# 567 instead of 448 segments before the shared turns of a graph kernel's edge loop, and two chunks per turn in place of one

## What was changed

The boundary between the first and the later part moves from segment 448 to 567. A shared turn loads, keys and sums two chunks in place of one, so there are half as many shared turns for the same number of chunks plus spare ones. VectorE makes the two keys and one-hots at the end of its turn (behind the addition of the forward sums of the turn before), and TensorE sums them one turn later, at the place where it summed its one chunk; the two results are added to the totals one after the other, each behind a wait for the one before. The one-hots become four tiles of their own. The count of sources by block is laid over 96 and 32 partitions in place of 64 and 64. To make room, some small tables move into a tile that is unused at that time, and the second start row is built in the tile of the first. Left out of the diff below are those moves and the narrowed slices of the count.

```diff
--- before.py
+++ after.py
@@ -54,15 +54,21 @@
     return -(-most_chunks(ch) // P) * P
+def shared_chunks():
+
+    return -(-4 * MAX_SHARED // P) * P
+
+
 SEGS = -(-E // CH)
 HW = P // 2
 WINDOWS = -(-N // HW)
 SQ = 7
-EARLY_ROWS = 64
+EARLY_ROWS = 81
+TALLY_ROWS = 96
 EARLY_SEGS = SQ * EARLY_ROWS
 EA1 = EARLY_SEGS * CH
 EB = E - EA1
-EARLY_EP, LATE_EP = EA1 // EARLY_ROWS, EB // EARLY_ROWS
+EARLY_EP, LATE_EP = EA1 // TALLY_ROWS, EB // (P - TALLY_ROWS)
 BASE_B = EA1 + CHS
 TALLY_AFTER = 8
 MIN_TURNS = E // CH // BUFS, EB // CHS // BUFS
@@ -139,7 +145,7 @@
         h_dram = nc.dram_tensor("h_rows", (NB * P, C), FP32).ap()
         qp_dram = nc.dram_tensor("qp_rows", (NB * P, 2 * H), FP32).ap()
         bwd_dram = nc.dram_tensor("backward_rows", (E + 2 * CHS + 2 * CH, BW), FP32).ap()
-        NCT, NCS = table_chunks(CH), table_chunks(CHS)
+        NCT, NCS = table_chunks(CH), shared_chunks()
         tab_i = nc.dram_tensor("chunk_tables_i", (2, 2 * NCS), I32).ap()
         tab_f = nc.dram_tensor("chunk_tables_f", (1, 2 * NCS), FP32).ap()
@@ -160,12 +166,10 @@
         off_s, blk_s = (Z[0:1, spare_z + n * 2 * NCS:spare_z + (n + 1) * 2 * NCS].bitcast(I32) for n in range(2))
         less_first_s = Z[:, spare_z + 4 * NCS:spare_z + 6 * NCS]
         shared_at = spare_z + 6 * NCS
-        shared_rows = [Z[:, shared_at + u * TS * BW:shared_at + (u + 1) * TS * BW].rearrange("p (t w) -> p t w", t=TS) for u in range(2)]
-        shared_at += 2 * TS * BW
-        shared_hot = [Z[:, shared_at + u * CHS:shared_at + (u + 1) * CHS].rearrange("p (t w) -> p t w", t=TS) for u in range(2)]
-        shared_at += 2 * CHS
+        shared_rows = [Z[:, shared_at + u * TS * BW:shared_at + (u + 1) * TS * BW].rearrange("p (t w) -> p t w", t=TS) for u in range(4)]
+        shared_at += 4 * TS * BW
         jump = Z[:, shared_at:shared_at + NB1]
-        first = [sb(f"first{k}", [P, NB1]) for k in range(2)]
+        first = [YHF[:, (NB1 - 8) * P:(NB1 - 8) * P + NB1], sb("first1", [P, NB1])]
         loops = sb("loops", [P, 12], I32)
         flags = sb("flags", [P, 1], I32)
@@ -178,8 +182,8 @@
         lower_b = sb("lower_b", [P, P], BF16)
         upper_b = sb("upper_b", [P, P], BF16)
         valid = sb("valid", [P, 1])
-        thr, thr_h = sb("thr", [P, NT]), sb("thr_h", [P, NT])
-        below = [sb(f"below{k}", [P, NT]) for k in range(2)]
+        thr, thr_h = (YHF[:, NB1 * P - (n + 1) * NT:NB1 * P - n * NT] for n in range(2))
+        below = [YHF[:, NB1 * P - 3 * NT:NB1 * P - 2 * NT], sb("below1", [P, NT])]
         go = sem("waits_met")
         ea16_copied = sem("ea16_copied")
...
@@ -528,7 +532,7 @@
                 X, PQ, qp_dram, tables_in, qp_stored):
-    ch, CQ = CHS, table_chunks(CHS) // P
+    ch, CQ = CHS, shared_chunks() // P
     G = P // C
     rounds = [(b, min(G * G, NB - b)) for b in range(0, NB, G * G)]
@@ -577,7 +581,7 @@
         @block.vector
         def _(dve):
             link = chained(dve, vec)
-            nc.vector.tensor_scalar(below[:, 0:NB1], below[:, 0:NB1], float(EARLY_EP), 0.5, ALU.add, ALU.mult).then_inc(halved, 1)
+            nc.vector.tensor_scalar(below[:, 0:NB1], below[:, 0:NB1], float(LATE_EP), 0.5, ALU.add, ALU.mult).then_inc(halved, 1)
             nc.vector.memset(wh[:, :], 0.0).then_inc(blank, 1)
             nc.vector.memset(wn2_h[:, :], 0.0).then_inc(blank, 1)
             link(nc.vector.memset(bias_h[:, :], 0.0))
@@ -622,8 +626,8 @@
         @block.tensor
         def _(pe):
             pe.wait_ge(halved, 1)
-            nc.tensor.matmul(total_p[:, 0:NB1], ones[0:EARLY_ROWS, :], below[0:EARLY_ROWS, 0:NB1], start=True, stop=True)
-            nc.tensor.matmul(late_p[:, 0:NB1], ones[EARLY_ROWS:P, :], below[EARLY_ROWS:P, 0:NB1],
+            nc.tensor.matmul(total_p[:, 0:NB1], ones[0:TALLY_ROWS, :], below[0:TALLY_ROWS, 0:NB1], start=True, stop=True)
+            nc.tensor.matmul(late_p[:, 0:NB1], ones[TALLY_ROWS:P, :], below[TALLY_ROWS:P, 0:NB1],
                              start=True, stop=True).then_inc(totals, 1)
             nc.tensor.transpose(joined_p[0:H, 2 * P:2 * P + H + 1], wt["wf2"][:, :], ident[0:H + 1, 0:H + 1]).then_inc(wf2_turned, 1)
@@ -964,8 +968,8 @@
         tallied, src_in, late_end, floated = sem("tallied"), sem("src_in"), sem("late_end"), sem("floated")
         if tally is not None:
             space, thr, diff = tally
-            src_f, junk = space[:, 0:EARLY_EP], space[:, EARLY_EP:2 * EARLY_EP]
-            src_i = space[:, 2 * EARLY_EP:3 * EARLY_EP].bitcast(I32)
+            src_f, junk = space[:, 0:LATE_EP], space[:, LATE_EP:2 * LATE_EP]
+            src_i = space[:, 2 * LATE_EP:3 * LATE_EP].bitcast(I32)
         block = own.enter_context(nc.Block())
         @block.sync
...
@@ -1423,14 +1427,15 @@
              "loaded", "gathered", "keys_read", "ea_turned", "hot_s_ready", "hot_ready", "hot_turned", "turned_out",
              "hid_done", "relu_done", "fwd_done", "added", "idx_ready", "sent", "ranked", "rank_read"))
         vec, init, ea_set, spare_ready = sem("vec"), sem("init"), sem("ea_set"), sem("spare_ready")
-        crow_off, crow_blk, cless_first, crows, chot = shared
-        clo = two("clo", [P, TS])
+        crow_off, crow_blk, cless_first, crows = shared
+        clo = [own.enter_context(nc.sbuf_tensor(f"{tag}_clo{n}", [P, TS], FP32)) for n in range(4)]
+        chot = [own.enter_context(nc.sbuf_tensor(f"{tag}_chot{n}", [P, TS, P], FP32)) for n in range(4)]
         cloaded, clo_ready, chot_ready, csum_done, cadded = (sem2(n) for n in (
             "cloaded", "clo_ready", "chot_ready", "csum_done", "cadded"))
-        jump_row = own.enter_context(nc.sbuf_tensor(f"{tag}_jump_row", [1, T, NB], FP32))
+        begun, jump_set = sem("begun"), sem("jump_set")
         spare = two("spare", [P, T])
         begin_row = own.enter_context(nc.sbuf_tensor(f"{tag}_begin_row", [1, T, NB], FP32))
-        INIT = 8
+        INIT = 7
         block = own.enter_context(nc.Block())
         @block.sync
@@ -1448,12 +1453,13 @@
                 sp.dma_start(dsti[u][:, :], s_dst[bass.ds(off, CH)].rearrange("(p t) -> p t", t=T)).then_inc(loaded[u], 16)
                 sp.dma_start(ea[u][:, :, 0:EA], s_ea16[bass.ds(off, CH), :].rearrange("(p t) d -> p t d", t=T)).then_inc(loaded[u], 16)
             def load_sums(c, u):
-                off = sp.value_load(crow_off[0:1, bass.ds(2 * c + u, 1)], min_val=0, max_val=EA1)
                 if started(c):
                     sp.wait_ge(csum_done[u], c)
                     plain(sp, go)
-                sp.dma_start(crows[u].rearrange("p t w -> p (t w)"),
-                             bwd_dram[bass.ds(off, CHS), :].rearrange("(p t) w -> p (t w)", t=TS)).then_inc(cloaded[u], 16)
+                for h in range(2):
+                    off = sp.value_load(crow_off[0:1, bass.ds(4 * c + 2 * u + h, 1)], min_val=0, max_val=EA1)
+                    sp.dma_start(crows[2 * u + h].rearrange("p t w -> p (t w)"),
+                                 bwd_dram[bass.ds(off, CHS), :].rearrange("(p t) w -> p (t w)", t=TS)).then_inc(cloaded[u], 16)
             def early_sent(pairs):
                 for u in range(2):
@@ -1511,7 +1517,6 @@
             for u in range(2):
                 nc.vector.memset(ea[u][:, :, EA:EA + 1], 1.0).then_inc(ea_set, 1)
             nc.vector.tensor_copy(begin_row[:, :, :], first[0:1, 0:NB].unsqueeze(1).to_broadcast([1, T, NB])).then_inc(init, 1)
-            nc.vector.tensor_copy(jump_row[:, :, :], jump[0:1, 0:NB].unsqueeze(1).to_broadcast([1, T, NB])).then_inc(init, 1)
             for u in range(2):
                 nc.vector.memset(bwd[u][:, :, H:H + 1], 1.0).then_inc(init, 1)
                 nc.vector.memset(fwd[u][:, :, H:FW], 1.0).then_inc(init, 1)
@@ -1525,7 +1530,7 @@
                 lower = dve.value_load(row_lower[0:1, at], min_val=0, max_val=NB)
                 upper = dve.value_load(row_upper[0:1, at], min_val=0, max_val=NB)
                 if c is not None:
-                    dve.wait_ge(cadded[u], c + 1)
+                    dve.wait_ge(cadded[u], 2 * (c + u))
                 dve.wait_ge(fwd_done[u], i + 1)
                 if started(i) or u:
                     dve.wait_ge(added[1 - u], 2 * before(i, u)[0] + 2)
@@ -1537,19 +1542,19 @@
             dve.wait_ge(spare_ready, 2)
             def add_sums(c, u, i):
-                b = dve.value_load(crow_blk[0:1, bass.ds(2 * c + u, 1)], min_val=0, max_val=NB)
-                dve.wait_ge(csum_done[u], c + 1)
+                w, v = before(c, u)
+                dve.wait_ge(csum_done[v], w + 1)
                 j, v = before(i, u)
                 dve.wait_ge(added[v], 2 * j + 2)
-                f = F[:, bass.ds(b * P, P)]
-                nc.vector.tensor_tensor(f, f, sum_p[u][0:FW, P:2 * P], ALU.add).then_inc(cadded[u], 1)
+                for h in range(2):
+                    b = dve.value_load(crow_blk[0:1, bass.ds(4 * w + 2 * (1 - u) + h, 1)], min_val=0, max_val=NB)
+                    if h:
```

(73 more changed lines are left out.)

## What the kernel has to compute

```python
N, E = 12500, 400000
edge_index = jnp.stack([src, dst])          # dst is sorted, src is random
x = _layernorm(x + _L0_gnn_ref(x, edge_index, edge_attr_3, ...))
x = _layernorm(x + _L1_gnn_ref(x, edge_index, edge_attr_16, ...))

def _L1_gnn_ref(x, edge_index, edge_attr, ...):
    past, future = (edge_index[0], edge_index[1])
    x_p = x[past]
    x_f = x[future]
    flow_fwd = jnp.concatenate([x_f, x_p, edge_attr], axis=1)
    flow_bwd = jnp.concatenate([x_p, x_f, edge_attr], axis=1)
    flow_total_in = jnp.concatenate([flow_fwd, flow_bwd], axis=0)
    flow_processed = _mlp(flow_total_in, Wf1, bf1, Wf2, bf2)     # 80 -> 64, relu, 64 -> 64
    dest = jnp.concatenate([future, past], axis=0)
    flow_total = jax.ops.segment_sum(flow_processed, dest, num_segments=x.shape[0])
    return _mlp(flow_total, Wn1, bn1, Wn2, bn2)
```

## Where the time went without the edit

| | before |
|---|---|
| median of 3 runs | 16733.08 us (16718.19 to 16733.79) |
| profiled execution | 16727.49 us, its span 16725.7 us, mean granted clock 0.73 |
| PE busy | 10150.1 us (61%) |
| PEld busy | 7773.2 us (46%) |
| DVE busy | 8749.8 us (52%) |
| ACT busy | 3385.8 us (20%) |
| POOL busy | 12054.5 us (72%) |

### One profiled run, no edit

The page is one execution under the profiler, slowest core; times in us unless marked ns, Lnnn a source line. Parts: engine busy times, 40 slices in busy tenths (PEclk is TensorE's granted clock), DMA queues, the critical chain, the costliest instruction groups (busy, mean ns, idle before and its releaser), DMA issues. The chain is left out here.

```text
span 16725.7 us, 275687 instructions
## 1 busy us (share of the span) xinstructions
PE 10150.1 (61%) x48596; PEld 7773.2 (46%) x48596; DVE 8749.8 (52%) x25571; ACT 3385.8 (20%) x11240; POOL 12054.5 (72%) x12771
## 2 busy tenths in 40 slices
PE   4555555544444554455566666666666777777779
PEld 3444444444444444444444444444444555555559
DVE  5555555556555555555544444444444555555557
ACT  1222222222000000000222222222222222222221
POOL 6777777774777777777477777777777777777770
PEclk6666665666555555555688888888888999999999
DMA  2111111113111111111111111111112333333334
GB/s 42 16 16 16 16 15 15 15 15 74 15 15 15 15 15 15 15 15 15 29 43 43 43 43 43 43 43 43 43 43 49 69 69 69 69 69 69 69 68 129
DMA packets 1853840, 653.67 MB, mean 39 GB/s; under 512 B 1571308, under 2 KB 1684428, under 8 KB 1853006
## 3 DMA queue, kind: packets, MB, share of 16 engines
q0 software_dynamic: 401952, 415.23, 11.3%
q1 hardware_dynamic: 1449608, 236.31, 9.0%
q10 hardware_dynamic: 2246, 1.77, 0.1%
HBM read 535.79 MB, written 149.80 MB: 41 GB/s over the span
## 5 line engine op out<-in xcount | busy, mean ns | idle before, releaser
L1123 PE MATMUL conv_agg<-conv_wx,conv_hot 128*128 128x193 f32 (+1 forms) x12544 | 3960.9, 491 | 3954.0 <-DVE conv_wx L1047 3954.0
L1123 PEld LDWEIGHTS conv_agg<-conv_wx,conv_hot 128*128 128x128 f32 x12544 | 3282.6, 309 | 4632.0 <-DVE conv_wx L1047 3490.9
L1479 POOL DMA_INDIRECT backward_rows<-flow_bwd,flow_idx x3136 | 3079.0, 982 | 959.0 <-issue 956.0
L1013 POOL DMA_INDIRECT conv_rows<-h_rows,conv_srci x3136 | 2958.6, 943 | 1047.2 <-issue 920.1
L1490 POOL DMA_INDIRECT flow_qp<-qp_rows,flow_srci x3136 | 2999.6, 956 | 961.9 <-issue 802.6
L1013 POOL DMA_INDIRECT conv_rows<-in_x,conv_srci x3136 | 2962.6, 945 | 995.0 <-issue 937.8
L1693 PE MATMUL flow_hid_p<-flow_qp,ident 128*128 128x512 f32 x1568 | 1076.0, 774 | 1554.3 <-DMA flow_qp<-qp_rows,flow_srci 1552.6
L1039 DVE TENSOR_TENSOR Z<-Z,conv_agg 64x193 f32 (+1 forms) x1568 | 518.3, 331 | 2825.3 <-PE conv_agg L1123 2822.8
L1625 ACT ACTIVATE flow_hot_t<-flow_hot_p 128x512 f32<-128x512 f32 x784 | 468.4, 597 | 5835.5 <-PE flow_hot_p L1676 5835.5
L1047 DVE TENSOR_TENSOR conv_wx<-conv_rows,conv_wgt_p 128x768 f32<-128x768 f32 (+1 forms) x1568 | 1392.6, 888 | 480.0 <-DMA conv_rows<-h_rows,conv_srci 340.6
L1095 ACT ACTIVATE conv_wgt_p<-conv_logw 128x24 f32<-128x24 f32 (+1 forms) x1568 | 301.5, 192 | 6377.4 <-DVE conv_logw L1074 6377.4
(11 more groups left out here) (313 smaller groups left out, 14578.8 us busy)
## 6 DMA issues: line engine op xcount, KB each, us to landing
Z<-backward_rows SPq DMA_DIRECT2D x334, 264.0 KB
bwd_rows<-backward_rows SPq DMA_DIRECT2D x196, 264.0 KB
conv_rows<-in_x,conv_srci POOLq DMA_INDIRECT x3136, 2.4
conv_rows<-h_rows,conv_srci POOLq DMA_INDIRECT x3136, 2.4
flow_qp<-qp_rows,flow_srci POOLq DMA_INDIRECT x3136
backward_rows<-flow_bwd,flow_idx POOLq DMA_INDIRECT x3136
conv_srci<-edges_src SPq DMA_DIRECT2D x1568, 2.0 KB
conv_dsti<-edges_dst SPq DMA_DIRECT2D x1568, 2.0 KB
```

The source lines that it names most:

```text
L1013: pool.indirect_dma_start(out=rows[u][:, j, :], out_offset=None, in_=table[:, :], in_offset=bass.IndirectOffsetOnAxis(ap=srci[u][:, j:j + ...
L1123: last = nc.tensor.matmul(agg[u][:, 0:W], hot[u][:, j, :], wx[u][:, j, :], start=(j == 0), stop=(j == T - 1))
L1479: pool.indirect_dma_start(out=bwd_dram[:, :], out_offset=bass.IndirectOffsetOnAxis(ap=idx[u][:, j:j + 1].bitcast(U32), axis=0), in_=bwd[u] ...
```

## Timing with the edit

New time over old: 1.0017, so close to no change.

The changed kernel takes 16756.52 us (median of 20 runs, 16739.99 to 16764.08) against 16724.77 us for the kernel before (20 runs, 16711.3 to 16742.13): ratio 1.0017, 95% interval 1.0011 to 1.0023. It is some 30 us slower: 32 us by the medians, 28 us by the ratio. The times lie in two groups: before the change ten of 16711 to 16718 and ten of 16731 to 16742 us, so that their median falls between the groups; after it eight of 16740 to 16749 and twelve of 16754 to 16764 us. From lower group to lower group the change costs 30 us, from upper to upper 27 us (medians of the groups). The profiled execution took 16763.08 us, its span is 16761.3 us.

The account below looks back on a forecast made before the run. TensorE and VectorE were both expected at or past GpSimd's 10.19 us: a 10.55 us turn, 0.36 us more over 214 turns, +77 us, plus a few us for first dense turns. 16733 + 82 = 16815 us, range 16735 to 16920 us.

Parts of the forecast that it names:

- one shared chunk a turn was free: Shared turns: GpSimd issues 786 gathers and scatters in 1000 us without a shared chunk, 785 with one, 10.19 us a turn either way.
- moving the boundary shortens nothing in the loop: Loop of turns: moving the boundary from segment 448 to 567 alone was to save no time.
- the last stage does not shrink: Late chunks: about 1123 late rows a block in place of 1747, still two chunks of 1024; 195 or 196 chunks again.
- The forecast's 1.79 us a chunk: Last stage: the time taken for each of its 196 chunks before the change, about 1.79 us.
- the turn of 10.55 us: Shared turn with two chunks: 10.55 us, 0.36 us more than GpSimd's 10.19, over 214 turns +77 us.
- TensorE, forecast 7.41 + 1.92 + 1.10 = 10.43 us: TensorE's shared turn: 7.41 us of work, 1.92 us for eight more matmuls, 1.10 us of relu wait.
- VectorE, forecast 10.19 us and an allowance of 0.3 us: VectorE's shared turn: work, non-slack idle, one-hot, addition, issue and key sum to 10.19 us; perhaps 10.5 with waits and register loads.
- a few us for the first dense turns at a lower clock: First shared turns with two chunks: a few us on top of the +77 us, for a lower clock.
- The rival of the forecast: Shared turns: new work covers relu wait and issue gaps, GpSimd still paces at 10.19 us, about 16730 us; within 0.2%: 0.18.

## Looking back

### Why the forecast had the right mechanism and the wrong size

The forecast was 16815 us, 82 us slower; measured were some 32 us slower (16756.52 against 16724.77 us). The 16757 us lie inside the forecast's range of 16735 to 16920 us, but the forecast cost was 2.6 times the measured one, and 0.78 of the chance stood on slower by over 0.2% where 0.17% was measured. Of the distance to 16815 us, 8 us come from the time that it started from, 16733 us of three runs, where 20 runs have 16724.77 us.

**The main cause.** In a turn that sums two chunks, VectorE needs 7.23 us of work and 3.07 us in which it waits for no other engine, 10.30 us in all (701.92 us busy in 1000 us, 97.1 turns). GpSimd, which set the pace before, needs 10.19 us for its eight indirect DMAs. Over all 214 such turns the turn is 10.33 us, so (10.33 - 10.19) x 213 = 30 us, and the last gather starts 27 us later. GpSimd pays in steps: it keeps its 10.19 us while the index that VectorE makes for its scatters comes later and later, from 1.97 to 0.36 us ahead of the first scatter, then stands once for 1.5 to 2.0 us, one turn in 13. These 17 stops make 27 us of the 30; the kernel before and the two runs below whose turn was 10.19 us have none. Why it stands behind the first of the four scatters, when the code waits for the index ahead of it, is not shown. With the second one-hot alone taken from VectorE, and TensorE at its full 16 matmuls, the turn was 10.19 us again and the time 16731.92 us, not to be told from the kernel before on that chip (ratio 1.0004, 0.9994 to 1.0013). With the second chunk's eight matmuls taken from TensorE, and VectorE at full work, the turn stayed at 10.36 us and the ratio at 1.0021. With the whole second chunk left out, and the boundary and the new place of the work kept, the turn was 10.19 us and the ratio 1.0005.

**Right: one shared chunk a turn was free, and moving the boundary shortens nothing in the loop.** The forecast held that GpSimd's 10.19 us hide one chunk's work. With the boundary at 567 and one chunk a turn the turn was 10.19 us. All of GpSimd's DMAs stay, whichever turns are shared, and its busy time is 12055.2 us against 12054.5.

**Right: the last stage does not shrink.** It was forecast at 195 or 196 chunks, and has 196 (345.0 us against 344.3 us), although 109,696 rows are left in place of 170,624. By the count of the sources 97 of the 98 blocks still have over 1024 late rows, so two chunks each. Moved 21 segments further, to 588, the boundary leaves 132 chunks, and the kernel takes 16642.13 us, 76 us less than before the change. A gain from the boundary begins only where the blocks' late rows fall to one chunk. The forecast's 1.79 us a chunk was 1.76 us (345.0 us for 196).

**Failed: the turn of 10.55 us, 0.36 us more than GpSimd's.** It was 0.14 us more, 10.33 us. The forecast had put both TensorE and VectorE at or past GpSimd's pace; only VectorE was. Two terms were too large.
- *TensorE, forecast 7.41 + 1.92 + 1.10 = 10.43 us: its work before, eight more matmuls, and its wait for the relu of the turn before.* Measured are 8.86 us of work and 1.10 us of the relu wait, 9.96 us, and 0.34 us in which it waited for VectorE. The relu wait stood. The work was 0.47 us less. The second chunk's matmuls added 1.73 us and not 1.92: both chunks' matmuls, one behind the other, took 3.65 us a turn (354.7 us in 97.1 turns), with 273 ns for one as before, so that this is no matter of the clock. The other matmuls took 0.28 us less a turn, as the granted clock rose from 0.97 to 1.00; the final two took 1.02 us in place of 1.18 (99.3 us in 97 turns, 115.6 us in 98 before). TensorE keeps up at 10.19 us with 16 chunk matmuls.
- *VectorE, forecast 10.19 us and an allowance of 0.3 us for waits between the engines and a register load.* This is the term that made the size wrong. The sum of 10.19 us was nearly the measured 10.30. The additions themselves were 1.15 us for the second one-hot (2.36 against 1.21), 0.12 us for the key, 0.28 us for the second addition, and 0.62 us of gap before it, where 0.34 had been counted. The allowance for waits between engines was wrong in kind: VectorE waited for nobody. The forward sums, the chunk sums and the landed scatter were all there when it asked for them: no wait of VectorE for TensorE or for a DMA is left from 15000 to 16000 us. Over all turns behind the first ones its turn is 10.32 us.

**Not settled, small: a few us for the first dense turns at a lower clock.** At 14121 and 14129 us, in the first shared turns, VectorE did wait for TensorE's sums, 2.8 and 2.0 us where its gaps are otherwise 1.5 and 0.3 us, about 3 us in all, and the clock was 0.93 from 14100 to 14200 us. The size fits the forecast; that the clock made these waits is not shown.

**The rival of the forecast, both engines just under GpSimd's pace,** which had the chance of 0.18 for a time within 0.2%, came true for TensorE, and missed for VectorE by 0.11 us a turn. Its reason, that the new work covers the relu wait, did not: the wait stayed at 1.10 us. Where three engines stand within 4% of each other (9.96, 10.19 and 10.30 us), an allowance of 0.3 us decides the size of the outcome, and it should have been bounded by the rows: VectorE's gaps of its own were all in the trace before.

**What stays open.** 3 us of the 28 up to `node_mlp` are not the second chunk's work; the runs with one one-hot and with one chunk a turn show them too (16655.9 and 16656.4 against 16653.0 us before the change). `flow` itself started 1 to 2 us later in these (8303.8 and 8304.3 against 8302.7 us), but in the changed kernel 1 us earlier (8301.7), so that this may be scatter between executions. That the place of the key and one-hot at the end of the turn matters was not tried by itself.

### What to carry to other kernels

Work added to a loop is free until the next engine reaches the pace of the one that leads; add up for each engine its busy time and the idle time that nobody else causes. Leave out a wait only if it shrinks when the engine is late, as VectorE's wait for the scatter did (198.8 us in 1000 us before, none after); TensorE's wait for the relu stayed at 1.10 us a turn and counts. The busy share does not name the engine that sets the pace: with two chunks a turn TensorE was busy for 86%, GpSimd for 75% and VectorE, which set it, for 70%. Padding by group is a staircase: moving 36% of the rows out of a stage (170,624 to 109,696) took away no chunk, and the next 10,752 rows took away 64, so count the groups on each side of the boundary before it is set. A fuller TensorE can be a faster one (its final two matmuls 1.02 us in place of 1.18), so look for a row at full clock before its matmuls are priced.

### What the runs showed of the hardware that was not expected

**The granted clock rises and falls with what TensorE does in a turn.** With one chunk a turn it was 0.97 and with two 1.00; with VectorE as loaded as with two chunks but eight matmuls fewer on TensorE it fell to 0.94. It is not the number of matmuls alone: that run has as many a turn as the kernels with one chunk, at 0.97 and 0.96, and differs in where TensorE waits (for VectorE's one-hot in place of the gather). The two matmuls of the edge features took 122.0 us there in place of 105.7 us in 1000 us. The Trainium skill, "TensorE: Matmul & The Clock Gate", section "What's actually happening", says that the throttled state is the default and that activity releases it; the rows of these kernels agree, with 0.83 in the turns without chunks and 1.00 in the densest.

**The last stage is up to 20 us longer or shorter, at different clocks.** `node_mlp` follows `backward_sums`, is the same in all kernels, and took 72.7 us to the end of the span before the change (16653.0 to 16725.7), 80.2 us after it and 59.4 us in the run with one one-hot. Busy times and clock of that stretch, in the changed kernel and in the run with one one-hot on VectorE:

```profile
16681.00:16761.00 80.00, 67.13 (x246) 47.55 (x246) 28.59 (x57) 17.63 (x29) 0.00 (x0) 0.62 0.12 20
```
```profile
16655.00:16715.00 60.00, 44.06 (x246) 31.14 (x246) 28.50 (x58) 17.20 (x29) 0.00 (x0) 0.94 0.17 27
```

The same 246 matmul records take 67 us at a clock of 0.62 and 44 us at 0.94. The two groups of times of the kernel before are about 20 us apart too (16711 to 16718 and 16731 to 16742 us), and the profiles fit: the 59.4 us belong to an execution of the lower group of its kernel (16717.09 us), the 80.2 us to one of the upper group (16763.08 us). That the clock of this stage makes the two groups is likely but not shown, as no profile of each group of one kernel was taken; and not every kernel shows two, as nine of the ten times with one chunk a turn lie from 16728 to 16739 us. The start of the stage tells the kernels apart better than the times do.

**Where the code loads registers, VectorE stands still.** Ahead of the first addition of the forward sums, behind two loads of a block number into registers, VectorE stood for 1.49 us in each turn (144.1 us in 97 turns), charged to "issue"; the kernel before has the same gap (146.8 us in 99 turns), and it is a seventh of the turn that now sets the pace. Ahead of the second chunk's addition, behind one load, it stood for 0.62 us. That the loads make these gaps is read from the code; no run left them out. The Trainium skill, "DMA: Bandwidth & Descriptors", section "Latency and other measured facts", gives some 600 ns as the floor of one `tensor_load`; two of them would be 1.2 us, an estimate from that figure if such a load is what the kernel's `value_load` becomes, which no run here shows; the gap here is longer.
